# A seventh query block ahead of the first attention step of a decoder layer on one core

## The edit

The seventh query block (u = 6) is made ahead of the loop, in the second bank of `O`, where the twelve unread products stood; the eighth (u = 7) in step 0; step 1 makes none, and from step 2 on each step makes the block it made before. The lists of ScalarE, VectorE and GpSimd follow: the seventh block's squares, norms and parts are in step 0, the eighth's at other places of step 1, none in step 2. Two of the four parts of the third group of query weights move behind the first step's exponentials on ScalarE and to the end of step 1 on VectorE. GpSimd's splitting of the output weights, and the loads after the first two, come one step later.

```diff
--- before.py
+++ after.py
@@ -217,6 +217,8 @@
             return P32[:, u * 512:(u + 1) * 512].bitcast(F16) if u < 4 else QTOKR[:, u % 2, :]
 
         def qbank(u):
+            if u == 6:
+                return O[:, 512:1024]
             return S[:, u * 512:(u + 1) * 512] if u < 4 else OUTB[:, :] if u % 2 and u < 20 else QB[:, :]
 
         def kvbank(n):
@@ -274,6 +276,9 @@
         def prep_at(g, lag):
             b, r = divmod(g - lag, HEADS)
             return (b + 1) * NT + r // 2 if r % 2 == 0 and r < 8 and 0 <= b < B - 1 else None
+
+        def query_at(g):
+            return 6 + g if g < 2 else g + 5 if 3 <= g < STEPS - 5 else None
 
         def kv_at(g):
             b, r = divmod(g, HEADS)
@@ -467,8 +472,8 @@
                     load_row(out_at(g, -1))
                 if 0 <= g - 4 - 2 * HEADS:
                     store_tern(g - 4 - 2 * HEADS)
-                if b == 0 and 1 <= h < HEADS - 1:
-                    load_wout(h + 1)
+                if b == 0 and 2 <= h:
+                    load_wout(h)
                 for p in piece_at(g + 1):
                     load_sum(p)
                 if g >= 1 and g + 5 < STEPS:
@@ -602,7 +607,10 @@
                     pe.wait_ge(xt[t], 16 * b)
                 if b == 0 and t == 0:
                     pe.wait_ge(wq_lo, DC * (q + 1))
-                if 6 <= u < 20:
+                if u == 6:
+                    pe.wait_ge(k_lo, 2)
+                    pe.wait_ge(v_lo, 2)
+                elif 6 < u < 20:
                     pe.wait_ge(q_lo, u - 1)
                 elif u >= 20:
                     pe.wait_ge(q_lo, u if u > 20 else 19)
@@ -645,6 +653,8 @@
                 for t in range(NT):
                     if t % 2 == 0 and g >= 1:
                         pe.wait_ge(o_lo, 2 * (g - 1) + t // 2 + 1)
+                    if t == 2 and g == 0:
+                        pe.wait_ge(q_lo, 7)
                     o = o_half(t // 2)[:, t % 2, :]
                     for j in range(NT):
                         a = j * N + t * P
@@ -719,9 +729,7 @@
                 queries(u)
             pe.wait_ge(pos_ready, 1)
             queries(5)
-            pe.wait_ge(q_lo, 4)
-            for i in range(12):
-                nc.tensor.matmul(S[:, 0:512], onesb[:, :], wq_w(0, i % DC, 0), start=True, stop=True)
+            queries(6)
             for g in range(STEPS):
                 scores(g)
                 if g == 2 * HEADS:
@@ -735,7 +743,9 @@
                     keys_values(kv_at(g))
                 if g >= HEADS:
                     outputs(g - HEADS)
-                if g + AHEAD < STEPS:
+                if g == 0:
+                    queries(7)
+                elif 2 <= g < STEPS - AHEAD:
                     queries(g + AHEAD)
             values(STEPS - 1)
             for n in LAST_ORDER:
@@ -1063,25 +1073,32 @@
             query_squares(5)
             query_high(4)
             query_high(5)
-            for c in range(DC):
+            for c in range(2):
                 query_weight(2, c)
 
             for g in range(STEPS):
                 b, h = divmod(g, HEADS)
                 if out_at(g, 0) is not None:
                     out_copy(out_at(g, 0))
-                if g >= 1 and g + 5 < STEPS:
-                    query_squares(g + 5)
+                if g != 1 and query_at(g) is not None:
+                    query_squares(query_at(g))
                 for half in range(2):
                     exponentials(g, half)
-                if g >= 1 and g + 5 < STEPS:
-                    query_high(g + 5)
+                if g == 1:
+                    query_squares(7)
+                elif query_at(g) is not None:
+                    query_high(query_at(g))
+                if g == 0:
+                    for c in range(2, DC):
+                        query_weight(2, c)
                 if prep_at(g, 3) is not None:
                     input_high(prep_at(g, 3))
                 if out_at(g, 3) is not None:
                     h_high(out_at(g, 3))
                 if g >= 1:
                     head_high(g - 1)
+                if g == 1:
+                    query_high(7)
                 if kv_at(g) is not None:
                     kv_copy(kv_at(g))
                 if kv_at(g) is not None:
@@ -1466,14 +1483,18 @@
                     weight_scales_set()
                 if g >= 1:
                     head_sums(g - 1, 0)
-                if g >= 1 and g + 5 < STEPS:
-                    query_low(g + 5)
+                if g != 1 and query_at(g) is not None:
+                    query_low(query_at(g))
                 if g >= 1:
                     head_sums(g - 1, 1)
                 probabilities(g, 1)
                 if g >= 1:
                     head_low(g - 1, 0)
                     head_low(g - 1, 1)
+                if g == 1:
+                    query_low(7)
+                    for c in range(2, DC):
+                        query_weight(2, c)
                 if kv_at(g - 1) is not None:
                     value_low(kv_at(g - 1))
                 if prep_at(g, 3) is not None:
@@ -1740,14 +1761,14 @@
             for u in range(6):
                 query_norm(u)
             for g in range(STEPS):
-                if g >= 1 and g + 5 < STEPS:
-                    query_norm(g + 5)
+                if query_at(g) is not None:
+                    query_norm(query_at(g))
                 if kv_at(g - 1) is not None:
                     key_norm(kv_at(g - 1))
                 if prep_at(g, 2) is not None:
                     input_rstd(prep_at(g, 2))
-                if g < HEADS:
-                    wout_parts(g)
+                if 1 <= g <= HEADS:
+                    wout_parts(g - 1)
                 if out_at(g, 1) is not None:
                     out_rstd(out_at(g, 1), 0, o_mv, OUT_EPS, o_rs)
                 if out_at(g, 2) is not None:
```

## The computation

```python
x = x + attention(layernorm(x))           # the part the change touches
x = x + experts(layernorm(x), ids, ctx)   # one of 4 gated experts per token
x = x + ffn(layernorm(x))                 # ternary weights, 8-bit activations

def attention(x):                         # x: [4, 512, 512]
    xn = layernorm(x) * g_norm
    q, kv = xn @ Wq, xn @ Wkv             # Wq: [512, 2048]
    k, v = kv[..., :128], kv[..., 128:]
    q, k = 4 * l2norm(q), 4 * l2norm(k)   # per head
    out = softmax(q @ k.T) @ v            # 64 (sequence, head) pairs
    return layernorm(out @ Wout) * g_out  # Wout: [2048, 512]
```

## The kernel as it stood

| what | value |
|---|---|
| time, median of 3 | 944.1 us (943.15 to 949.06) |
| the profiled execution's own time | 944.92 us |
| its span | 943.2 us |
| TensorE (PE) busy | 921.9 us, 98% |
| VectorE (DVE) busy | 704.0 us, 75% |
| ScalarE (ACT) busy | 618.3 us, 66% |
| GpSimd (POOL) busy | 329.8 us, 35% |
| chain that ended last | PE 84%, DVE 5%, ACT 2%, issue 2% |
| granted TensorE clock | 0.999 |

### Profiler output for the unedited kernel

One profiled execution on the slowest core, in us unless ns is written; L12 is line 12 of the kernel. 1 busy time (PEld: TensorE's weight loads), 2 busy tenths in 40 slices (PEclk: granted clock), 3 DMA queues, 4 the chain that ended last, 5 costly groups with the idle time before them and its releaser, 6 DMA issues.

```text
span 943.2 us, 19322 instructions
## 1 busy us (share of the span) xinstructions
PE 921.9 (98%) x6665; PEld 525.7 (56%) x6680; DVE 704.0 (75%) x1543; ACT 618.3 (66%) x1574; POOL 329.8 (35%) x456
## 2 busy tenths in 40 slices
PE   7999999999999999999999999999999999999996
PEld 5466666655656555655665665566544444444443
DVE  6799978787886777787767767688475468877785
ACT  4877777777777765776666676676402259988582
POOL 3577857222342313333232323131052011322232
PEclk9999999999999999999999999999999999999999
DMA  7546645677776655564635455546985997444353
GB/s 235 120 114 123 138 103 111 148 196 185 208 157 166 148 140 106 131 124 112 127 77 125 106 113 102 113 115 141 232 214 129 209 202 170 112 98 93 90 129 90
DMA packets 299456, 130.82 MB, mean 139 GB/s; under 512 B 268960, under 2 KB 273568, under 8 KB 299360
## 3 DMA queue, kind: packets, MB, share of 16 engines
q1 hardware_dynamic: 295280, 116.20, 56.1%
q0 software_dynamic: 4080, 13.39, 4.1%
HBM read 42.76 MB, written 21.51 MB: 68 GB/s over the span
## 4 chain that ended last, share of the span: by engine, by line
PE 84%; DVE 5%; ACT 2%; issue 2%; SPq 1%; POOL 1%; DMA 1%; DVEq 0%; POOLq 0%; ACTq 0%
PE S L271 7%; PE S L269 7%; PE S L270 7%; PE O L651 6%; PE O L655 6%; PE O L653 6%; PE QB L269 6%; PE QB L270 6%; PE QB L271 6%; PE OUTB L270 5%; PE OUTB L271 5%; PE OUTB L269 5%; PE S L790 4%; PE OUTB L824 4%; PE O L760 1%
## 5 line engine op out<-in xcount | busy, mean ns | idle before, releaser
L651 PE MATMUL O<-V,P 128*128 128x129 f16 x1024 | 176.5, 220 | 1.3 <-DVE P L1323 1.2
L655 PE MATMUL O<-V,P 128*128 128x129 f16 x1024 | 176.5, 220 | 0.0
L653 PE MATMUL O<-V,P 128*128 128x128 f16 x1024 | 176.4, 219 | 0.0
L1321 DVE CAST P<-P 128x1024 bf16<-128x1024 f32 x128 | 94.0, 734 | 107.8 <-ACT P L975 107.7
L1323 DVE TENSOR_TENSOR P<-P 128x1024 f16<-128x1024 f32 x128 | 160.8, 1256 | 4.4
L975 ACT ACTIVATE P<-S,cst 128x1024 f32<-128x1024 f32 x128 | 142.6, 1115 | 27.9 <-PE S L271 25.2
L1692 POOL TENSOR_SCALAR qst<-qs 128x4 f32<-128x4 f32 x64 | 14.7, 230 | 340.6 <-ACT junk L958 340.6
L958 ACT ACTIVATE junk<-QB 128x128 bf16<-128x128 f32 x208 | 54.8, 278 | 99.2 <-PE QB L271 99.1
L986 ACT ACTIVATE OTOK<-O,rd 128x128 f16<-128x128 f32 x256 | 80.9, 377 | 43.0 <-DVE rd L1328 42.5
L651 PEld LDWEIGHTS O<-V,P 128*128 128x128 bf16 x1024 | 100.3, 98 | 9.5 <-DVE P L1323 2.3
L653 PEld LDWEIGHTS O<-V,P 128*128 128x128 bf16 x1024 | 100.2, 98 | 7.2
(11 more groups left out here) (285 smaller groups left out, 2001.0 us busy)
## 6 DMA issues: line engine op xcount, KB each, us to landing
SIDE<-in_L_ffn_w_dram SPq DMA_DIRECT2D x64, 256.0 KB, 3.1
OTA<-sorted_rows SPq DMA_DIRECT2D x4, 1028.0 KB, 6.7
OTA<-in_L_attn_Wq_dram SPq DMA_DIRECT2D x4, 1024.0 KB, 9.3
SIDE<-in_L_attn_Wout_dram SPq DMA_DIRECT2D x16, 256.0 KB, 3.0
SIDE<-in_ctx_dram SPq DMA_DIRECT2D x16, 256.0 KB, 2.9
ctx_split<-SIDE SPq DMA_DIRECT2D x16, 256.0 KB, 2.6
ROWB<-in_x_dram SPq DMA_DIRECT2D x16, 256.0 KB, 3.2
w_tern<-SIDE SPq DMA_DIRECT2D x32, 128.0 KB, 3.1
```

The source lines that it names most:

```text
L651: nc.tensor.matmul(o, ph(g)[:, a:a + P], V[:, b % 2, j, 0:129], start=j == 0, stop=False)
L653: nc.tensor.matmul(o[:, 0:128], ph(g)[:, a:a + P], V[:, b % 2, j, 160:288], start=False, stop=False)
L655: last = nc.tensor.matmul(o, pl(g)[:, a:a + P], V[:, b % 2, j, 0:129], start=False, stop=j == NT - 1)
L1321: nc.vector.tensor_copy(ph(g)[:, cols], P32[:, cols]).then_inc(p_hi, 1)
```

## Measured

New time over old: 1.003, so close to no change.

The changed kernel takes 948.08 us (median of 22 runs, 944.05 to 953.07) against 945.46 us (942.74 to 950.3) of the kernel before in the same runs: a ratio of 1.003, with a 95% interval of 1.0019 to 1.0041. That is some 2.8 us slower. The profiled execution took 949.7 us, its span is 948.0 us. That is 4.8 us more than the span before (943.2 us), but 2.3 of them lie between the start of the last values (head 63) and the end (276.15 us against 273.88), a stretch that took 273.2 to 274.9 us in the other profiles with the change: this one execution was long there.

The account below looks back on a forecast made before the run. TensorE, busy 98% of the span, was taken to bound the kernel. Of 2.6 us gain, 2.2 stay at step 2 and VectorE's 0.6 us delay uses up the lead, leaving nothing to a small gain: 943.6 us, range 941.0 to 946.0.

Parts of the forecast that it names:

- the gain on offer: First two steps: one set of twelve wide products falls out, about 2.6 us of TensorE issue, 0.3%, the whole gain.
- The first scores do not move: Before step 0's scores: seventh block's products fill the wait for a transpose DMA, so scores still start near 40.1 us.
- the first values start some 0.3 us later: Step 0: VectorE's 1.13 us of low parts come first, two weight parts of about 0.9 us each leave; 2.2 us gain left.
- VectorE's fullness: VectorE, 17.63 of 18 us busy, runs about 0.6 us later from step 3; TensorE's lead is gone by step 6.
- The slower side: Step 1: VectorE falls further behind, eighth and ninth blocks stall TensorE on late weight parts; about 946 us.

## Review

### Why the prediction was wrong

Forecast were 943.6 us, 941 to 946, no change beyond 1%; measured were 948.1 us. The change stays within 1%, but it goes the other way and out of the range.

**Main cause.** The changed kernel is 0.3% slower because the seventh query block now needs its buffer before the fifth block has been turned out of it. That transpose, queued behind a 1 MB load, took 6.71 us; ScalarE waited 2.47 us for it, VectorE's list stood behind ScalarE, TensorE waited 3.60 us for the first values and then ran some 3 us at its lower clock level. With a buffer of its own for that block alone the kernel took 942.7 us, ratio 0.9978 to the kernel before, and with the load alone issued behind the transposes 943.0 us, ratio 0.9983, where the changed kernel has 1.003. The same move of the load in the kernel before changed nothing that the runs show (1.0006).

**What bounds the kernel, and the gain on offer.** Forecast: TensorE bounds it, and a set of twelve products, about 2.6 us of issue, is the whole gain, of which 2.2 us are left at step 2 (2.6 less the 0.3 below is 2.3). That held where the wait was gone: with the buffer of its own, TensorE was 2.1 us ahead of the kernel before at the values of head 1 (the second; heads are counted from 0), counted from the first scores.

**The first scores do not move.** Forecast: they still hang on a transpose and start near 40.1 us. They do hang on it (a wait of 0.71 us), and from the first query product to the first scores it is 19.00 to 19.05 us in all seven profiles, five with the change and two without. By the trace's own time they started at 38.4 to 39.1 us in the five and at 39.4 and 40.1 in the two. That spread is there already in the products for keys and values (first one at 14.0 to 14.4 us against 14.9 and 15.1), ahead of anything that was changed. Single profiles do not settle whether it is chance.

**The step that failed: the first values start some 0.3 us later.** The forecast counted ScalarE's high parts, VectorE's low parts and the probabilities one after the other, and had no term for what ScalarE itself must wait for. The line in the kernel that makes a block's high parts wait for the transpose of the block two before it was not priced. In the kernel before, that transpose landed 3.1 us before the seventh block's high parts began, so the wait never showed. Moved ahead by one step, it became the last to end. Behind the first scores the values came 2.4 us later (11.53 against 9.09), not 0.3. With the wait gone (the buffer of its own) they came 0.1 us sooner (8.95). That fits with the weight parts: VectorE had 2.2 us less of them ahead of the probabilities (3.63 us for four before, 1.41 for the two left), where the forecast counted 1.8.

How slow the transpose is depends on what is queued ahead of it: those of the fifth and sixth block landed 6.7 and 6.9 us after their issue behind the load, and 2.7 and 4.2 us after it ahead of the load. The Trainium skill ("DMA: Bandwidth & Descriptors", section "Queues, rings and completion order") says that each DMA engine takes the descriptors of a ring in order. The trace agrees, with the times just given.

**The price that was not in the sum: the clock.** During the 3.60 us TensorE did nothing, and about 1 us after it resumed its granted clock fell to 0.50. The 48 products of the first values started over 4.04 us instead of 2.66. With unread products in the gap the clock stayed at 1.00 and they took 2.66 us; the kernel took 946.6 us, ratio 1.0021, which the medians alone cannot tell from the changed kernel's 1.003. In the traces the fall cost about 1.9 us, so this gap cost more than its length. The clock of all the runs bears it out: the mean of an execution was below 0.996 in eight of the 22 runs of the changed kernel and in none of the 12 with the gap filled. The Trainium skill ("TensorE: Matmul & The Clock Gate", Part 1) says that half rate is the state at rest and that activity releases it. The trace agrees in its levels, 1.00 and 0.50.

**VectorE's fullness.** Forecast: VectorE, 17.63 of 18 us busy, would be about 0.6 us later than before from step 3 on and eat up TensorE's lead by step 6. The 17.63 us are from 82 to 100 us, later than where the forecast used them, but VectorE is as full earlier (15.1 of 16 us between 44 and 60), and the values at 96.53 that it put in step 6 are those of head 6, made in step 7. The reasoning held where the wait was gone: with the buffer of its own, of a lead of 2.1 us at head 1, 0.46 us was left at head 6. From one head's values to the next it is 7.89 us in the kernel before; to those of heads 2, 3, 4 and 6 it was 0.2 to 0.5 us more, with TensorE waiting for VectorE's low parts. The changed kernel lost as much at the same four heads, from 2.34 us behind at head 1 to 4.01 us behind at head 6. Behind head 6 nothing was made good because TensorE had no gap to give back: it was busy 50.00 of 50 us between 100 and 150 us in both kernels, while VectorE was busy 41.1 and 43.4. So the delay at head 6 is there unchanged at head 63.

**The slower side.** The forecast named it (VectorE falls behind in step 1, 946 us) but by another mechanism, late weight parts. In the changed kernel TensorE waited for no weights. Only in a variant, with the seventh block's low parts put behind the probabilities on VectorE (945.6 us), did such a wait show, 2.0 us.

**What stays open.** With the buffer of its own the kernel was 0.22% faster than before (0.07 to 0.38%), about 2 us, of which the trace behind the first scores shows 0.46 us. Where the rest lies is not shown: in the two profiles the first scores come 1.17 us earlier and the stretch behind the last values is 1.05 us longer, and both vary between profiles of like kernels. GpSimd's later splitting of the output weights was not tried by itself.

### What to carry to other kernels

Before a piece of work is moved ahead in a ring of buffers, read every wait that its producer has, the one for the buffer above all, and find in the trace when that wait ends today: a wait that has long ended when it is reached (here by 3.1 us) does not show in a profile, and it comes out when that slack is spent. Price a transfer by what is queued ahead of it, not by its median time. And where several engines' lists stand one behind the other, a late buffer on one of them holds all: putting VectorE's work in another order gave back 0.22% of the kernel's time, a buffer of its own 0.52%.

### What the runs showed of the hardware

A single idle stretch of TensorE, 3.60 us, was followed by a fall of the granted clock that came about 1 us after work had resumed, not during the idle time; the clock then stayed at 0.50 for some 3 us although the products ran without a gap, with narrow products starting 0.11 us apart instead of 0.056. The wait of 1.16 us at the same place in the kernel before was not followed by a fall, nor was one of 2.0 us with VectorE's low parts put behind the probabilities.

The transposes of the fifth and sixth query block took 6.7 and 6.9 us from issue to landing behind a 1 MB load on the same queue, and 2.7 and 4.2 us ahead of it; in the kernel before 6.5 and 6.0 us behind it, 4.0 and 3.6 us ahead of it.
